# The preparation jobs of a group's second pair stand one to three units further on in every engine's program

**Profile.** One profiled execution on the slowest core, in us unless ns is written; L12 is line 12 of the kernel. 1 busy time (PEld: TensorE's weight loads), 2 busy tenths in 40 slices (PEclk: granted clock), 3 DMA queues, 4 the chain that ended last, 5 costly groups with the idle time before them and its releaser, 6 DMA issues. The chain is left out here.

```text
span 2881.5 us, 49440 instructions
## 1 busy us (share of the span) xinstructions
PE 2638.6 (92%) x20084; PEld 1885.9 (65%) x20114; DVE 2762.7 (96%) x1593; ACT 2255.2 (78%) x4030; POOL 2623.5 (91%) x907
## 2 busy tenths in 40 slices
PE   1899999999898999999999989899999999995999
PEld 1666767767676767676666767676767766662554
DVE  7899999999999999999999999999999999987998
ACT  3869797878788787969787877878796978756886
POOL 6799999999999999999999999999999999893564
PEclk9999999999999999999999999999999999997999
DMA  5002020101001020202010100102020201005776
GB/s 144 2 2 89 2 89 2 74 17 59 31 18 72 1 89 2 88 2 88 2 61 29 58 32 16 74 2 88 2 89 1 88 2 59 30 1 206 269 271 226
DMA packets 43587, 178.41 MB, mean 62 GB/s; under 512 B 7192, under 2 KB 8992, under 8 KB 35168
## 3 DMA queue, kind: packets, MB, share of 16 engines
q1 hardware_dynamic: 29760, 136.87, 12.6%
q10 hardware_dynamic: 11552, 37.85, 3.9%
q0 software_dynamic: 2048, 0.53, 0.6%
HBM read 106.53 MB, written 67.63 MB: 60 GB/s over the span
## 5 line engine op out<-in xcount | busy, mean ns | idle before, releaser
L415 POOL TENSOR_TENSOR s_hs<-s_hs,cbc 128x2048 f32<-128x2048 f32 x512 | 2312.3, 4550 | 73.4 <-DVE s_hs L817 70.3
L817 DVE TENSOR_TENSOR_SCAN s_hs<-da,slot 128x1024 f32<-128x1024 f32 x1024 | 2254.6, 2265 | 23.6 <-PE slot L648 20.2
L514 ACT ACTIVATE da<-dtt,s_aneg 128x508 f32<-128x508 f32 x2048 | 1284.3, 706 | 30.2 <-DVE s_hs L817 26.3
L648 PE MATMUL slot<-diag,u_tok 64*128 64x256 f32 x8192 | 1173.2, 405 | 97.5 <-DVE s_hs L817 87.5
L677 PE MATMUL yp<-s_ident,s_hs 128*128 128x128 f32 x8192 | 1121.7, 280 | 8.8 <-POOL s_hs L415 7.9
L677 PEld LDWEIGHTS yp<-s_ident,s_hs 128*128 128x128 f32 x8192 | 886.8, 142 | 307.3 <-issue 252.7
L648 PEld LDWEIGHTS slot<-diag,u_tok 64*128 64x128 f32 x8192 | 714.2, 188 | 372.2 <-DVE s_hs L817 186.8
L944 POOL TENSOR_TENSOR h_bias<-h_in,bias 128x1024 f32<-128x1024 f32 x64 | 150.3, 2350 | 127.9 <-DVE o L1082 108.4
L450 ACT ACTIVATE ez<-pp,knee 128x1024 f32<-128x1024 f32 x64 | 71.1, 1111 | 248.6 <-PE pp L685 248.5
L534 ACT ACTIVATE diag<-id,bmat 128x64 f32<-128x64 f32 x1024 | 250.7, 336 | 0.0
L1021 PE MATMUL acc<-s_wq,qt 128*128 128x512 bf16 x994 | 229.9, 380 | 1.7 <-issue 0.2
(11 more groups left out here) (145 smaller groups left out, 1337.4 us busy)
## 6 DMA issues: line engine op xcount, KB each, us to landing
cbc<-c_scratch SPq DMA_DIRECT2D x64, 1024.0 KB, 4.6
h_scratch<-h2o SPq DMA_DIRECT2D x16, 2048.0 KB, 6.8
h_in<-h_scratch ACTq DMA_DIRECT2D x64, 512.0 KB, 4.2
out_h<-o SPq DMA_DIRECT2D x64, 512.0 KB, 3.0
s_hs<-in_ffn_wT ACTq DMA_DIRECT2D x8, 512.0 KB, 9.4
s_eraw<-in_lora_down,s_idx POOLq DMA_INDIRECT x64, 3.7
s_wst<-part SPq DMA_DIRECT2D x6, 129.5 KB
c_scratch<-ct SPq DMA_DIRECT2D x16, 32.0 KB, 1.6
```

Source lines behind the costliest of these rows:

```text
L415: nc.gpsimd.tensor_tensor(h, h, cbc[:, 4 * n:4 * n + 4, :].rearrange("p n (b t) -> p b n t", b=GB), ALU.mult).then_inc(p_ready, 1)
L514: m = nc.scalar.activation(da[:, gi % NDA, :, i, 1:SEQ], dtt[:, (k // 2) % 2, k % 2, :].rearrange("p (b t) -> p b t", b=GB)[:, :, 1:SEQ], ...
L648: m = nc.tensor.matmul(to[:, :, half * HALF:(half + 1) * HALF], ut[rows, (k // 2) % 2, 2 * pr + half, (k % 2) * P:(k % 2 + 1) * P], diag[r ...
L817: nc.vector.tensor_tensor_scan(hs[:, u % NHS, :], da[:, (u // 2) % NDA, 2 * (u % 2):2 * (u % 2) + 2, :, :].rearrange("p b n t -> p (b n t) ...
```

**Starting point.**

| What | Value |
|---|---|
| Median of 3 runs | 2884.0 us (2883.13 to 2884.22) |
| The profiled execution: its time, its span | 2883.44 us, 2881.5 us |
| VectorE busy | 2762.7 us, 96% |
| PE busy | 2638.6 us, 92% |
| GpSimd busy | 2623.5 us, 91% |
| ScalarE busy | 2255.2 us, 78% |
| Scan, L817, x1024 | 2254.6 us busy, 2.20 us each |
| Maximum `dtt`, L826, x64 | 77.1 us busy, 1205 ns |
| Products `ux`, L837, x128 (two for a pair) | 81.1 us busy, 675 ns |

**Computes.**

```python
h = lora_down[ids] @ lora_up                        # (64, 128, 1024), rank 16
x = layernorm(h)
dt_in, B, C = split(x @ x_proj_w.T)                 # 32, 16, 16
dt = softplus(dt_in @ dt_proj_w.T + dt_proj_b)
dA = exp(dt[..., None] * A)                         # A = -exp(A_log), 16 states
dBx = dt[..., None] * B[:, :, None, :] * x[..., None]
def step(hid, inp):                                 # over the 128 tokens
    dA_t, dBx_t, C_t = inp
    hid = dA_t * hid + dBx_t
    return hid, einsum('bdn,bn->bd', hid, C_t)
h = h + scan(step) + D * x
...                                                 # layernorm, FP8 linear layer, residual
```

**Patch.** The second pair of each group has its maximum one unit later, x one unit, the products `ux` and the u job three units, ScalarE's `u_out` one granule. E, G and the variance of the next group stand one unit later. Nothing else moves; the operations and the data are the same.

```diff
-PE_X = {6: 1, 23: 2, 37: 3, 49: 4}
-PE_U = {8: 1, 25: 2, 39: 3, 51: 4}
-PE_E, PE_G, PE_R, PE_C, PE_B = 14, 16, 28, 30, 54
+PE_X = {7: 1, 23: 2, 37: 3, 49: 4}
+PE_U = {11: 1, 25: 2, 39: 3, 51: 4}
+PE_E, PE_G, PE_R, PE_C, PE_B = 15, 17, 28, 30, 54
 ACT_SP = {2: 1, 10: 2, 17: 3, 23: 4}
-ACT_UT = {6: 1, 14: 2, 21: 3, 27: 4}
+ACT_UT = {7: 1, 14: 2, 21: 3, 27: 4}
...
-DVE_MAX = {4: 1, 21: 2, 35: 3, 47: 4}
-DVE_UX = {6: 1, 23: 2, 37: 3, 49: 4}
-DVE_VAR = 16
+DVE_MAX = {5: 1, 21: 2, 35: 3, 47: 4}
+DVE_UX = {9: 1, 23: 2, 37: 3, 49: 4}
+DVE_VAR = 17
```

**After the run.** The kernel needs nearly the same time, 0.14% more.

| What | Before | After |
|---|---|---|
| Median of 20 runs | 2884.02 us (2881.69 to 2885.49) | 2888.26 us (2886.45 to 2889.49) |
| Ratio to before | | 1.0014, 95% interval 1.0008 to 1.0021 |
| Span of the profiled execution | 2881.5 us | 2885.0 us |
| VectorE busy | 2762.7 us | 2759.4 us |
| Scan, L817, x1024 | 2254.6 us busy | 2255.4 us busy |

The account below looks back on a forecast made before the run. VectorE, 96% busy, was taken to set the pace, with scans up to 9 held by PE's chain behind `et`. About 0.45 us lost in each of fifteen groups made 6.5 us: 2890.5 us, 8 in 10 between 2875 and 2897.

Parts of the forecast that it names:

- The anchor: Unit 6: PE stops until ScalarE has written `et`; the change doesn't touch this, and everything up to scan 9 hangs on PE.
- The waits that vanish buy nothing: VectorE: waits at the maximum and `ux` go, a longer one at `slot` comes; a group loses about 0.45 us.
- the other side of the forecast: If `et` doesn't hold PE in most groups, 20.5 us of waits go: about 2863 us; faster by over 0.2% given 0.2.
- E, G and variance: These jobs, moved later by the change, have slack; no loss was assigned to them.
- The size of a group's loss: Scans 7 to 9: they end at 1203.4, then `ux`, 1.26 us, to 1204.7 against 1204.2 before; about 0.45 us lost.
- The mis-sized term: Whole scan stage: the loss of about 0.45 us a group, over fifteen groups, makes 6.5 us.

**Why the prediction was right, and where its sum was off.**

(A group is 4 sequences, 64 scans on VectorE, counted from 0; `et` is the group's embedding as ScalarE copies it for PE, and `slot` the buffer in which PE leaves a scan's input.)

Forecast was a small loss, 2890.5 us, because the move would turn VectorE's waits at the moved jobs into a longer one for `slot` and not shorten a group; measured were 2888.26 us against 2884.02 us, a ratio of 1.0014. A loss above 0.2% had been held a little likelier (0.44) than a time within 0.2% (0.36), which came.

**The main cause** is the place of the products `ux`. A group's chain starts when ScalarE has written `et`; PE then has to do the residual products and the inputs of scans 7, 8 and 9 in turn. Before, VectorE did `ux`, 1.26 us, in time in which it would have waited for PE anyway. After, it idles there (2.80 us before scan 7) and does `ux` behind scan 9, on the path, so that scan 10 starts 12.36 us behind PE's first residual product instead of 11.75 us in one group (12.2 to 12.4 us instead of 11.9 us in most). This counts in the groups in which PE's clock falls behind its stop, fourteen of the last fifteen after the change: there the way over PE and these scans is the longest path from `et` to `et`, 156.95 us against 156.59 us. With only the products and the u job moved late, the kernel took 2891.84 us against 2883.57 us; with the full change but these two put back by two units, 2880.6 us against 2883.71 us. The first alone makes the loss, the second removes it. The u job, PE's transposition of the products, moved with them in both runs; that it is not the cause is read from the trace, where VectorE waits for nothing between `ux` and the end of the far reductions in groups 2 to 15 of the changed kernel.

**The anchor.** The prediction held that PE waits for `et` in most groups and that the change doesn't touch this. Right: PE stops for 2.7 us there in every group from the second on, before and after. With `et` copied one granule earlier, the changed kernel came down to 2876.79 us, and VectorE's wait for `slot` from 48.5 to 10.2 us. What the prediction didn't see is that the stop sets the length of a group only where PE's clock falls behind it.

**The waits that vanish buy nothing.** Right: the maximum's 9.9 us and the products' 10.6 us vanished, and the wait for `slot` grew from 17.3 to 48.5 us. With the maximum alone moved, the kernel took 2883.5 us against 2883.71 us. So the other side of the forecast, about 2863 us with both waits really gone, fell.

**E, G and variance** were said to have slack. Right: with them put back, 2890.24 us, no better than the change.

**The size of a group's loss** was forecast as 0.45 us; over thirteen groups it measured 0.49 us. That agrees by luck. The rows used came from group 7, one of the few in which PE ran at its full clock behind `et`. Up to scan 10 the working was exact for such a group: in group 1, the changed kernel's only one, VectorE waited 1.18 us before scan 7, where about 1 us was forecast, and scan 10 came 10.75 us behind the first residual product instead of 10.30 us, 0.45 us later. But the sum stopped there. It left out a wait of VectorE for ScalarE that only three such groups have before (100 to 2570 us):

```profile
DVE s_far L856 <- ACT junk L556: 1.9, 3, 0.6
```

In group 1 this wait shrank from 0.62 to 0.16 us, took up the delay, and the group lasted 155.62 us instead of 155.74 us: no loss. The loss came in the groups where PE's clock fell. There the wait before scan 7 was 2.66 to 2.83 us after (groups 2 to 15), both orders are about 1.6 us longer up to scan 10, and PE's path is then the longest. Of the 0.49 us, 0.36 us is the longer order in groups of that kind; the rest is that two of the thirteen groups kept the full clock before, at 155.7 us each, and none did after.

**The mis-sized term** is the last: fifteen times 0.45 us, 6.5 us, took every group as alike. Group 0 gains instead: from its `et` to the next it takes 174.42 us after and 177.64 us before. About 1.5 us of this is the later maximum, for which VectorE waits 2.62 us instead of 4.80 us: with the maximum alone moved, scans 10 to 26 of group 0 came 1.52 us earlier after `et`, with the products alone moved at most 0.08 us. The rest comes at scan 27, the one at 153.13 us before, ahead of which VectorE waited 4.21 us before and 2.86 us after; in the 4.1 us up to it PE's granted clock was 0.50 before and 0.70 after, and which of the moved jobs brings that was not settled. Thirteen groups then lose 6.4 us; 6.4 less about 3 is the 3.5 us by which the spans differ.

**What to carry to other kernels.**

Before moving a job away from a wait, find what the engine would do in that time: if nothing else is ready, the wait stays and the job comes on top at its new place. Follow a wait back to the event that closes the loop from one iteration to the next, here one small copy on ScalarE, and count from that event which work stands behind it on the longest path. When that event is moved, look for the next limit first: here ScalarE's own program was less than 1 us a group behind, 155.6 to 156.4 us against 156.59 us. And check a sum worked out from one group against the others: here the group that was read ran at a faster clock than most, and the loss forecast from it did not come in groups of its kind.

**What the runs showed of the hardware.**

TensorE's clock doesn't always follow the same idle time in the same way. Granted clock before, in two groups, behind PE's stop of 2.72 us (stretch, length, PE busy and instructions, granted clock as a share of full speed, DMA share, GB/s):

```profile
1193.90:1196.90 3.00, 2.98 (x27) 1.00 0.00 0
...
1349.60:1353.00 3.40, 3.34 (x20) 0.54 0.00 0
1353.00:1356.00 3.00, 3.00 (x25) 1.00 0.00 0
```

In the first group (7) the clock stayed at full speed and eight transpositions took 1.04 us; in the second (8) it fell to nearly the lower of its two levels (1.2 and 2.4 GHz), and the same eight took 1.92 us. The Trainium skill, TensorE: Matmul & The Clock Gate, Part 1, says that the throttled state is the default and that activity releases it; the fall behind the stop agrees, the first group shows that the same stop need not bring it. Before, groups 6, 7, 12 and 13 of groups 2 to 14 had 1.04 or 1.05 us there, the others 1.33 to 1.92 us; after, all thirteen had 1.86 to 1.92 us. Only groups 7 and 13 were short, 155.73 and 155.72 us from `et` to `et`: in groups 6 and 12 the clock fell a little later, behind the first transpositions (0.65 from 1040 to 1043 us in group 6), and they took 156.62 and 156.58 us, as long as the rest. So 1.7 of the 6.4 us lost in thirteen groups is that the two short groups were lost.

Whether such groups come goes with the place of the products and the u job. In the three kernels that have them at their latest place (the changed one, the one with E, G and the variance put back, the one with these two jobs alone moved) none of groups 2 to 14 is short; in the three that have them earlier (the kernel before, the one with the maximum alone moved, the one with these two jobs put back) two or three are. Why is not settled. With `et` early PE has no stop there, and the same eight transpositions took 1.04 us in every group from the second on, in both kernels. The clock then fell at another place in some groups: in group 4 of the changed kernel with `et` early PE stopped for 2.14 us about 37 us after `et`, and eight transpositions behind that took 1.97 us.
